# Expert weights of a routed layer held in SBUF and picked by TensorE registers

## What was changed

All 32 experts' weights of the second layer go into SBUF once: gate and up into the ring's space when the first layer's experts are done, down into space shared with routing tables when the rows are known. TensorE reads the two expert numbers of a step into registers, once for gate and up and once for down, and addresses the weights by them. Gate and up hold the tokens stationary and stream the expert's 192 columns, so the hidden values come out by tokens and are turned once more by TensorE and copied by ScalarE ahead of down. TensorE's order in a step becomes: turn tokens of s+1, gate and up of s, turn hidden of s-1, down of s-2. SyncE loads tokens in place of weights. BLOCK stays 128.

```
-        def load_block_weights(engine, s, k, j):
-            e = engine.value_load(blk_e[0:1, bass.ds(s * 2 + j, 1)], min_val=0, max_val=E1 - 1)
-            engine.dma_start(ew[:, k, j * 384:(j + 1) * 384],
-                             t["experts1_gu"][bass.ds(e, 1)].rearrange("a p f -> (a p) f")
-                             ).then_inc(weights_loaded[k], 16)
-            engine.dma_start(ew[0:H1, k, 768 + j * D:768 + (j + 1) * D],
-                             t["experts1_d"][bass.ds(e, 1)].rearrange("a p f -> (a p) f")
-                             ).then_inc(weights_loaded[k], 16)
+        def step_experts(engine, s):
+            return nc.values_load_multi_w_load_instructions(
+                blk_e[0:1, bass.ds(s * STEP_SPANS, STEP_SPANS)], engines=[engine], min_val=0, max_val=E1 - 1)[1]
...
+            def load_experts1():
+                sp.wait_ge(moe0.y_done, moe0.steps)
+                sp.dma_start(gu1_w.rearrange("p e w c f -> p e (w c f)"),
+                             t["experts1_gu"].rearrange("e p f -> p e f")).then_inc(gu1_loaded, 16)
...
+            def load_down1():
+                sp.wait_ge(moe1.rows_ready, 1)
+                sp.wait_ge(moe1.slots_ready, 2)
+                sp.dma_start(down1_w[0:H1, 0:E1 * D].rearrange("p (e d) -> p e d", d=D),
+                             t["experts1_d"].rearrange("e p d -> p e d")).then_inc(down1_loaded, 16)
...
+                def gate_up1(s, k, first):
+                    parity = k % 2
+                    e = span_experts(s)
+                    pe.wait_ge(moe.xt_copied, s + 1)
+                    if not first:
+                        pe.wait_ge(moe.h_ready, s - 1)
+                    for u in range(2):
+                        for c in range(DC):
+                            ins = mm(bank[2 + parity][:, u * 2 * H1:(u + 1) * 2 * H1],
+                                     xbT[:, parity, c, u * P:(u + 1) * P],
+                                     gu1_w[:, bass.ds(e[u], 1), :, c, :].rearrange("p e w f -> p (e w) f"),
+                                     start=(c == 0), stop=(c == DC - 1))
+                    ins.then_inc(moe.gu_done, 1)
+                def turn_hidden(s, k, first):
+                    parity = k % 2
+                    pe.wait_ge(moe.h_ready, s + 1)
+                    if not first:
+                        pe.wait_ge(moe.h_copied, s - 1)
+                    for u in range(2):
+                        ins = nc.tensor.transpose(bank[6 + parity][0:H1, u * P:(u + 1) * P], h_tok[:, parity, u, :],
+                                                  ident[:])
+                    ins.then_inc(moe.h_turned, 1)
+                def down1(s, k, first):
+                    parity = k % 2
+                    e = span_experts(s)
+                    pe.wait_ge(moe.h_copied, s + 1)
+                    if not first:
+                        pe.wait_ge(moe.y_copied, s - 1)
+                    for u in range(2):
+                        ins = mm(bank[4 + parity][:, u * D:(u + 1) * D], hT[0:H1, parity, u, :],
+                                 down1_w[0:H1, bass.ds(e[u] * D, D)], start=True, stop=True)
+                    ins.then_inc(moe.y_done, 1)
...
+                def copy_hidden(s, parity):
+                    act.wait_ge(moe.h_turned, s + 1)
+                    run(hT[0:H1, parity].rearrange("p u t -> p (u t)"), bank[6 + parity][0:H1, 0:2 * P], ACT.Copy
+                        ).then_inc(moe.h_copied, 1)
```

More of the change, by code:

```diff
@@ L50 @@
 ROWS0 = E0 * CAP
[L51 to L54, removed]
 STEP = 2 * P
 AHEAD = 8
+BLOCK = 128
+SPANS = E1 + (TOKENS * TOPK - E1) // BLOCK
+SPANS += -SPANS % (AHEAD * STEP // BLOCK)
+ROWS1 = SPANS * BLOCK
+BLOCKS = ROWS1 // P
+LEVELS = TOKENS // BLOCK
+STEP_SPANS = STEP // BLOCK
+GU1 = DC * 2 * H1
 STORES = 4
@@ L149, in program @@
         iota_e = sb("iota_e", [P, E0])
-        iota_blk = sb("iota_blk", [P, TILES])
-        iota_j = sb("iota_j", [P, BLOCKS])
+        iota_blk = sb("iota_blk", [P, LEVELS])
+        iota_j = sb("iota_j", [P, SPANS])
         iota_p = sb("iota_p", [P, P])
@@ L212, in program @@
         idxf = sb("idxf", [P, TOPK, TILES])
-        onehot = sb("onehot", [P, KT, E0])
-        prod = sb("prod", [P, KT, E0])
+        routing = ctx.enter_context(ExitStack())
+        onehot = sb("onehot", [P, KT, E0], stack=routing)
+        prod = sb("prod", [P, KT, E0], stack=routing)
+        place_hot = sb("place_hot", [P, KT, P], BF16, stack=routing)
+        block_hot = sb("block_hot", [P, KT, BLOCKS], BF16, stack=routing)
+        block_rows = sb("block_rows", [P, KT, 2, BLOCKS], BF16, stack=routing)
+        routing.close()
+        down1_w = sb("down1_w", [P, (E1 + 1) * D])
         chosen = sb("chosen", [P, TILES * E0], BF16)
@@ L222, in program @@
         part_f = sb("part_f", [P, 2, KT])
-        place_hot = sb("place_hot", [P, KT, P], BF16)
-        block_hot = sb("block_hot", [P, KT, BLOCKS], BF16)
-        block_rows = sb("block_rows", [P, KT, 2, BLOCKS], BF16)
         row_f = sb("row_f", [P, BLOCKS])
@@ L229, in program @@
         counts = sb("counts", [P, E1])
-        above = sb("above", [P, E1, TILES])
+        above = sb("above", [P, E1, LEVELS])
         nblk = sb("nblk", [P, E1])
@@ L234, in program @@
         ones_row = sb("ones_row", [P, E1])
-        behind = prod[0:1].rearrange("p a e -> p (a e)")[:, 0:BLOCKS * E1].rearrange("p (j e) -> p j e", e=E1)
-        blk_ef = sb("blk_ef", [1, BLOCKS])
-        blk_e = sb("blk_e", [1, BLOCKS], I32)
+        blk_ef = sb("blk_ef", [1, SPANS])
+        blk_e = sb("blk_e", [1, SPANS + 2 * STEP_SPANS], I32)
         sgate = sb("sgate", [P, TILES])
@@ L242, in program @@
         h_silu = sb("h_silu", [P, 2, 2, P])
+        h_tok = sb("h_tok", [P, 2, 2, H1])
+        behind = xb[0:1].rearrange("p n u d -> p (n u d)")[:, 0:SPANS * E1].rearrange("p (j e) -> p j e", e=E1)
+        gu1_w = ew[:].rearrange("p k f -> p (k f)").rearrange("p (e w c f) -> p e w c f", e=E1, w=2, c=DC)
+        def step_experts(engine, s):
+            return nc.values_load_multi_w_load_instructions(
+                blk_e[0:1, bass.ds(s * STEP_SPANS, STEP_SPANS)], engines=[engine], min_val=0, max_val=E1 - 1)[1]
         hT = sb("hT", [P, 2, 2, P])
@@ L315, in __init__ @@
                 self.blocks_ready = sem("blocks_ready") if n == 1 else None
+                self.h_turned = sem("h_turned") if n == 1 else None
+                self.h_copied = sem("h_copied") if n == 1 else None
                 self.tokens_loaded = (weights_loaded if n else [sem(f"tokens_loaded_{k}") for k in range(AHEAD)])
@@ L327, in program @@
         results_loaded = [sem(f"results_loaded_{a}") for a in range(TILES // 2)]
+        gu1_loaded, down1_loaded = sem("gu1_loaded"), sem("down1_loaded")
         moe0 = Moe(0, E0, ROWS0, tokens0_dram, results0_dram)
@@ L405, in _, with load_experts0, weights @@
                 spread(STATES_EACH * (BATCH - 2) + j, j)
[L407 to L416, removed]
+            def load_experts0():
+                def weights(s, k):
+                    sp.dma_start(ew[:, k, :], t["experts0_w"][bass.ds(s, 1)].rearrange("a p f -> (a p) f")
+                                 ).then_inc(weights_loaded[k], 16)
+                sp.wait_ge(y_added, 2 * STATE + 2)
+                sp.wait_ge(ln_out, TILES * 2)
+                sp.dma_start(dst_tokens(moe0.tokens), xn[:]).then_inc(moe0.tokens_stored, 16)
@@ L418, in expert_loads @@
                 for k in range(AHEAD):
[L419 to L422, removed]
+                    weights(k, k)
+                with sp.Fori(1, moe0.steps // AHEAD) as m:
                     for k in range(AHEAD):
                         s = m * AHEAD + k
-                        sp.wait_ge(moe.y_done, s - (AHEAD - 1))
-                        load_weights(s, k)
+                        sp.wait_ge(moe0.y_done, s - (AHEAD - 1))
+                        weights(s, k)
@@ new lines, in load_experts1, with load_tokens1 @@
+            def load_experts1():
+                sp.wait_ge(moe0.y_done, moe0.steps)
+                sp.dma_start(gu1_w.rearrange("p e w c f -> p e (w c f)"),
+                             t["experts1_gu"].rearrange("e p f -> p e f")).then_inc(gu1_loaded, 16)
+            def load_tokens1():
+                with sp.Fori(1, moe1.steps // AHEAD) as m:
+                    for k in range(AHEAD):
+                        s = m * AHEAD + k
+                        sp.wait_ge(moe1.xt_done, s - (AHEAD - 1))
+                        sp.dma_start(xb[:, k], dst_tokens(moe1.tokens[bass.ds(s * STEP, STEP), :])
+                                     ).then_inc(moe1.tokens_loaded[k], 16)
@@ L436, in result_loads @@
                     sp.dma_start(results(a), by_choice[:, :, a, :]).then_inc(results_loaded[a // 2], 16)
[L438 to L444, removed]
             if stop >= 2:
-                expert_loads(moe0, weights0, 1)
+                load_experts0()
                 sp.wait_ge(moe0.sh_y_done, 4)
@@ L452, in _ @@
```

(110 more changed lines are left out.)

## The computation

```
routing_weights = softmax(x @ gate_w.T)
topk_w, topk_idx = top_k(routing_weights, 4)
topk_w = topk_w / sum(topk_w)
out = sigmoid(x @ shared_expert_gate_w.T) * shared_out
for each expert:                      # 32 of them
    gu = x @ gu_w.T                   # 256 -> 2 x 96
    h = silu(gu[:, :96]) * gu[:, 96:]
    out += weight_of_expert[:, None] * (h @ dn_w.T)   # 96 -> 256
```

## Where the time went without the edit

| what | value |
|---|---|
| median time of 3 runs | 676.08 us (673.03 to 678.88) |
| profiled execution, its own time | 676.94 us |
| span of the profile | 675.2 us |
| TensorE matmul busy | 563.3 us (83%) |
| VectorE, ScalarE, GpSimd busy | 393.1, 339.8, 349.7 us |
| HBM read, written | 80.16 MB, 31.59 MB |

### One profiled run, no edit

How to read it: one execution, slowest core, us unless ns; L and a number is a source line. 1 busy time by engine, 2 the same in 40 slices (tenths; PEclk the granted TensorE clock), 3 DMA queues, 4 the chain that set the end, 5 groups by cost and what they waited for, 6 DMA issues and landing times.

```text
span 675.2 us, 10583 instructions
## 1 busy us (share of the span) xinstructions
PE 563.3 (83%) x3384; PEld 440.8 (65%) x3384; DVE 393.1 (58%) x906; ACT 339.8 (50%) x788; POOL 349.7 (52%) x272
## 2 busy tenths in 40 slices
PE   7998999999999999969899876047999189999910
PEld 5965777777777777746458755046548179999900
DVE  4842255887888799998863323089658113333325
ACT  4856688999899899983132311023231033323201
POOL 1000003677778588882357777430088716666633
PEclk8999899999999999989799979559899779999965
DMA  8778900122312213102904972350047469999245
GB/s 296 259 252 303 367 22 1 47 79 67 115 69 89 98 63 125 64 0 65 371 25 127 364 268 77 114 177 0 1 145 239 147 200 328 327 331 337 69 133 179
DMA packets 67420, 106.96 MB, mean 158 GB/s; under 512 B 8464, under 2 KB 55976, under 8 KB 67120
## 3 DMA queue, kind: packets, MB, share of 16 engines
q1 hardware_dynamic: 44848, 75.32, 32.7%
q10 hardware_dynamic: 14848, 15.47, 7.5%
q0 software_dynamic: 7680, 15.62, 6.9%
HBM read 80.16 MB, written 31.59 MB: 166 GB/s over the span
## 4 chain that ended last, share of the span: by engine, by line


## 5 line engine op out<-in xcount | busy, mean ns | idle before, releaser
L585 POOL DMA_INDIRECT results_dram<-yb,row_put x96 | 94.9, 988 | 57.2 <-issue 35.9
L544 POOL TENSOR_TENSOR y_ssm<-y_ssm,weighted 128x1024 f32<-128x1024 f32 x32 | 75.7, 2368 | 42.3 <-DVE weighted L1375 42.1
L1026 ACT ACTIVATE xbT<-bank 128x512 f32<-128x512 f32 x48 | 28.5, 597 | 121.3 <-PE bank L921 98.6
L1369 DVE TENSOR_TENSOR_SCAN bank<-bank,drive 128x512 f32<-128x512 f32 x64 | 78.5, 1227 | 1.9 <-POOL drive L525 0.3
L525 POOL TENSOR_TENSOR drive<-du_sb,b_bc 128x1024 f32<-128x1024 f32 x32 | 75.6, 2364 | 2.8 <-DMA c_bc<-bc_dram 2.8
L1026 ACT ACTIVATE probs<-probs,negmax 128x256 f32<-128x256 f32 x128 | 63.3, 501 | 7.9 <-DVE negmax L1348 7.8
L756 PE MATMUL bank<-vo_w,attT 128*128 128x256 f32 x256 | 61.7, 384 | 1.8 <-ACT attT L1026 1.3
L944 PE MATMUL bank<-xbT,ew 128*96 128x128 f32 x512 | 62.6, 276 | 0.2 <-ACT xbT L1026 0.2
L804 PE MATMUL bank<-probsT,ctxN_cur 128*128 128x512 f32 x128 | 60.6, 596 | 1.3 <-ACT probsT L1026 1.3
L748 PE MATMUL bank<-ctxT,qT 128*128 128x256 f32 (+1 forms) x256 | 61.4, 383 | 0.0
L742 PEld LDWEIGHTS bank<-xnT,qk_w 128*128 128x128 f32 x256 | 48.7, 190 | 18.9 <-issue 13.8
(11 more groups left out here) (175 smaller groups left out, 986.7 us busy)
## 6 DMA issues: line engine op xcount, KB each, us to landing
ew<-in_experts_w SPq DMA_DIRECT2D x16, 768.0 KB
b_bc<-bc_dram SPq DMA_DIRECT2D x16, 512.0 KB, 3.5
c_bc<-bc_dram SPq DMA_DIRECT2D x16, 512.0 KB, 4.7
slots_dram<-zeros SPq DMA_DIRECT2D x4, 2048.0 KB, 16.8
xb<-slots_dram ACTq DMA_DIRECT2D x32, 256.0 KB
ew<-in_experts_gu SPq DMA_DIRECT2D x40, 192.0 KB
fold_w<-in_fold_w SPq DMA_DIRECT2D x8, 640.0 KB, 6.0
ew<-in_experts_gu ACTq DMA_DIRECT2D x24, 192.0 KB
```

Source lines behind the costliest of these rows:

```text
L544: nc.gpsimd.tensor_tensor(y_ssm[:, c, :], y_ssm[:, c, :], weighted[:, c, :], ALU.add).then_inc(y_added, 1)
L585: nc.gpsimd.indirect_dma_start(out=moe.results, out_offset=bass.IndirectOffsetOnAxis(ap=row_put[:, 2 * s + u:2 * s + u + 1], axis=0), in_= ...
L1026: return nc.scalar.activation(out_, in_, func, **kw)
L1369: v.tensor_tensor_scan(bank[STATE_BANK][:], bank[DECAY_BANK[h]][:], drive[:, c, r], 0.0, ALU.mult, ALU.add).then_inc(scan_done, 1)
```

## Expected

TensorE was taken to set the pace in the second layer's expert loop. The sum was 676 - 7 (matmuls) + 2 (longer pipeline) + 14 (registers) = 685, with a little more hidden 683 us, 8 times in 10 between 668 and 712.

## On the chip

The edit cost 4.4% of the run time.

The kernel takes 706.75 us after the change (median of 4 runs, 703.92 to 706.94) against 677.11 us before (median of 4 runs): ratio 1.0437, 95% interval [1.0381, 1.0493].

| | before | after | difference |
|---|---|---|---|
| start of the span to the loop's first matmul | 543.0 us | 548.2 us | +5.2 |
| loop, first to last matmul | 100.9 us | 125.5 us | +24.6 |
| end of the loop to the end of the span | 31.3 us | 31.4 us | +0.2 |

What follows compares the result with a forecast made beforehand.

Steps and rivals of the forecast that it cites:

- the side: Whole kernel: slower by over 1%, chance 0.48, against 0.30 for within 1% and 0.22 for faster by over 1%.
- The matmuls' share: Second layer's expert loop: TensorE's own work falls from 3.06 to 2.84 us a step, 7 us less over 32 steps.
- The per-block weight loads: Second layer's expert loop: these loads go, but TensorE doesn't wait for them, so that alone is worth nothing.
- The step that failed: Expert loop: register loads and addresses take 1.2 to 2 us of TensorE's stream a step, 0.45 exposed, 14 us in all.
- The 2 us that the longer pipeline was to add at the end: End of the expert loop: hidden turned, copied, then down adds about 2 us.

## Afterwards

### Why the side and the range held, and the size did not

The prediction was 683 us, between 668 and 712, with 0.48 for a loss of over 1% as the likeliest of three outcomes; 706.75 us came, a loss of 29.6 us where 6.9 had been forecast. The side came out for the reason given, register work in TensorE's stream that its queue doesn't hide. The range held by its width alone: one term was less than half of what was measured, and another was missing.

**The main cause.** TensorE's own instruction stream became longer than its matmuls. Each step of the expert loop, two token blocks, now carries two register loads of the expert numbers (0.55 us each), four range checks (0.15 + 0.02 us each, besides the gaps between them) and six operations that work out weight addresses. Together with the waits the stream takes 3.9 us a step, where the matmuls need 2.82. Shown by runs: with fixed experts in place of the registers, the kernel took 675.9 us and the loop 93.2 us in place of 125.5; with only the range checks left out and all loads kept, 676.0 us; with loads and checks kept but fixed weight addresses, 683.85 us. So no part is dear by itself: the checks' removal alone gives back 30.7 us, and that of the addresses 23, more than the whole loss together, since the stream then fits behind the matmuls or nearly does.

**The matmuls' share was right.** The prediction took 2.84 us for a step's matmuls in the new order, and 7 us gained over 32 steps. Without registers the trace shows 2.82 us, and the loop is 7.7 us shorter than the old 100.9.

**The per-block weight loads were worth nothing, as forecast.** The DMA share in the loop fell from 0.92 to 0.35 (560 to 640 us), and TensorE hadn't waited for them: it was busy for all of these 80 us before.

**The step that failed: 0.45 us a step, 14 us in all, for registers that TensorE's queue would not hide.** The measured term is 125.5 - 93.2 = 32.3 us, 1.0 us a step. It was mis-sized in two ways. The register work was put at 1.2 to 2 us a step, read from a gap of 0.77 us in SyncE's queue with one register load in it. That load reads one number (0.27 us in the trace of the kernel before, and one check), where each of TensorE's reads two: two loads with their checks are 2.24 us a step. The addresses, which the prediction names and didn't price apart, are worth another 0.7 us a step (23 us over 32, with loads and checks kept but fixed addresses). And the exposed part was put at 0.45 us without a sum behind it. What counts is the sum: as long as the whole stream of a step was shorter than its matmuls, it was hidden; once longer, all of the difference was paid. At 3.11 us a step against 2.82, with loads and checks kept but fixed addresses, the loop lost 9.1 us; at 3.9 us it lost 32.3. The kernel before shows the border: with the same two loads and checks added to it, unused, it took 678.4 us against 676.0, because its stream of 3.10 us a step was hardly longer than its 3.06 us of matmuls. The shorter matmuls of the new order could save nothing, as the loop went at the stream's pace: 7.7 of the 32.3 us are that saving given back.

In the trace of the kernel before, the wait ahead of a step's down product is passed at 600.53 us, when the sixteen gate and up matmuls ahead of it, each with its weight load, are still to start (600.72 to 602.47): so far the stream runs ahead. The Trainium skill states in "TensorE: Matmul & The Clock Gate", section "Architectural detail: the array is 16× 32×32, not 1× 128×128", a queue of 64 entries on TensorE. These 32 records fit in it; that this depth is what stops the stream isn't shown.

**The term that was missing: 5.2 us before the loop.** The prediction saw no cost in loading the weights at once. The 3 MB of down weights go into space shared with routing tables, so their load can start only when the rows are known, at 527 us, while GpSimd is still scattering tokens. The scatters landed 5.0 us later than before and the loop started at 548.2 instead of 543.0 us. With one expert's down weights loaded in place of 32, both kernels with fixed experts, the time fell from 675.9 to 671.1 us and the first token load went out at 540.7 us again. (A loop's start alone varies by some 2 us between traces, 541.1 us in the kernel before with the loads added; the 4.8 us between these two kernels are medians of 10 runs each.) The Trainium skill says in "Trainium Kernel Development and Optimization", section "Key Constraints", that DMAs of different engines' queues run on the same 16 DMA engines and interleave; the trace agrees, with all of these engines busy (a DMA share of 1.00 between 527 and 540 us, against 0.34 before) while stores that GpSimd had issued within 0.2 us of their former times landed 5.0 us later.

**The 2 us that the longer pipeline was to add at the end** don't show in the changed kernel (31.4 us from the last matmul to the end, 31.3 before). With fixed experts it is 33.7 us, but by another path than the turning and copying of hidden values, which lie ahead of the last matmul. There the last three down products come within 3.1 us of each other (638.39 to 641.49), before within 4.8 us (639.09 to 643.92), and GpSimd, which stores them, ends 7.2 us behind the last matmul in place of 5.3. So even without the registers' cost the change comes to 675.9 us: 7.7 us gained in the loop, 5.3 lost ahead of it, 2.5 behind it (profiled spans). With only the range checks left out, and the experts still chosen by registers, it is the same, 676.0 us.

The sum with measured terms, on the profiled spans: 675.2 - 7.7 + 32.3 + 5.2 + 0.2 = 705.2 us.

### What to carry to other kernels

Where an engine that sets the pace reads registers, add up its whole instruction stream for one step (loads, checks, address operations, waits) and set the sum against its work of that step: here a stream of 3.10 us against 3.06 us of work cost 2.4 us over 32 steps, and one of 3.9 against 2.82 cost 32.3. Shortening the work lowers that border at the same time. A bulk load issued beside scattered stores can delay the landing of these stores, and whoever waits for the last of them (5 us here); and taking traffic off the DMA engines gained nothing where nobody waited for it.

### What the runs showed of the hardware that was not expected

- A register load on TensorE of two numbers from on-chip memory takes 0.55 us (median of 64), as long with its checks behind it as without. A check is 0.15 us for the register operation and 0.02 for the assert; leaving out the four of a step took 30.7 us off the kernel.
- Such loads can be wholly hidden: with 64 of them in the loop and no checks, TensorE was idle for 0.03 of 80 us.
- Where the stream was full, an expert's weights addressed by a register cost it some 0.12 us more than weights at a fixed address (23 us over 192 matmuls, as the program writes them). Whether the operation or the matmul takes it stays open; the operation's own record is 0.05 us. Without the range checks the same addresses cost nothing that shows (676.0 us).
- One 3 MB load from 527 us on, with a share of 1.00 of the DMA engines, moved the landing of the last scatter, issued within 0.2 us of its former time, by 5.0 us.
